# Banded grouped-query attention: query projection, squares and rotation moved ahead within a pipeline step

## What was changed

Within a step, three stages change places and nothing else does. TensorE projects the queries behind the contexts and in front of the scores and the turning (it stood behind both). ScalarE takes the squares of the projected queries in front of the copy of the turned queries. VectorE rotates the projected queries in front of the low half of the turned queries and of the keys. All waits and operands stay as they were.

```diff
--- before.py
+++ after.py
@@ -704,6 +704,16 @@
                                 mm = e.matmul(ctx_b[:, w * 256:(w + 1) * 256], values,
                                               pT[:, u.par, xs, w * 256:(w + 1) * 256], start=(i == 0), stop=(i == 2))
                         mm.then_inc(ctx_done, 1)
+                    u = unit(j, l, PROJ, part)
+                    if u:
+
+                        if u.g == 2:
+                            e.wait_ge(k_rot, u.tile + 1)
+                        elif u.g == 3:
+                            e.wait_ge(q_rot, u.n - 1)
+                        elif not (isinstance(u.n, int) and u.n == 0):
+                            e.wait_ge(q_rot, u.n)
+                        project(e, u, k.wq, slice(u.g * QW, (u.g + 1) * QW), proj_b[1 if u.g == 2 else 0]).then_inc(q_proj, 1)
                     u = unit(j, l, SCORE, part)
                     if u:
 
@@ -736,16 +746,6 @@
                         for h in range(G):
                             mm = e.transpose(turn_b[:, h * P:(h + 1) * P], m1[:, u.g, h * DH:(h + 1) * DH], k.ident[:, :])
                         mm.then_inc(q_turn, 1)
-                    u = unit(j, l, PROJ, part)
-                    if u:
-
-                        if u.g == 2:
-                            e.wait_ge(k_rot, u.tile + 1)
-                        elif u.g == 3:
-                            e.wait_ge(q_rot, u.n - 1)
-                        elif not (isinstance(u.n, int) and u.n == 0):
-                            e.wait_ge(q_rot, u.n)
-                        project(e, u, k.wq, slice(u.g * QW, (u.g + 1) * QW), proj_b[1 if u.g == 2 else 0]).then_inc(q_proj, 1)
                     t = own(j, l, KEYS, part)
                     if t:
 
@@ -803,11 +803,6 @@
 
                         s.wait_ge(ctx_done, u.n + 1)
                         nc.scalar.activation(cT[:, HI], ctx_view, ACT.Copy).then_inc(c_hi, 1)
-                    u = unit(j, l, TURN, part)
-                    if u:
-
-                        s.wait_ge(q_turn, u.n + 1)
-                        nc.scalar.activation(qT[:, HI], turn_view, ACT.Copy).then_inc(q_hi, 1)
                     u = unit(j, l, PROJ, part)
                     if u:
 
@@ -816,6 +811,11 @@
                         for h in range(G):
                             r = nc.scalar.activation(sq[:, u.par, h], bk[:, h * DH:(h + 1) * DH], ACT.Square, accum_out=ss[:, u.g, h:h + 1])
                         r.then_inc(q_sq, 1)
+                    u = unit(j, l, TURN, part)
+                    if u:
+
+                        s.wait_ge(q_turn, u.n + 1)
+                        nc.scalar.activation(qT[:, HI], turn_view, ACT.Copy).then_inc(q_hi, 1)
                     u = unit(j, l, SPLIT, part)
                     if u:
 
@@ -913,6 +913,14 @@
                         v.wait_ge(scored, u.n + 1)
                         nc.vector.tensor_reduce(nmax[:, u.g, :], score_banks[u.par][:, :].rearrange("p (i c) -> p i c", c=P), AX.X, ALU.max,
                                                 negate=True).then_inc(maxed, 1)
+                    u = unit(j, l, PROJ, part)
+                    if u:
+
+                        v.wait_ge(q_sq, u.n + 1)
+                        if not (isinstance(u.n, int) and u.n < 2):
+
+                            v.wait_ge(q_chain, u.n - 1)
+                        rotate(m1[:, u.g], m2[:, u.par], proj_b[1 if u.g == 2 else 0], 0, u.j).then_inc(q_rot, 1)
                     u = unit(j, l, TURN, part)
                     if u:
 
@@ -924,14 +932,6 @@
                         v.wait_ge(k_hi, t.tile + 1)
                         nc.vector.tensor_tensor(own_keys(t, LO), score_banks[(l - SPLIT) % 2][:, :].rearrange("p (h c) -> p h c", h=HKV),
                                                 own_keys(t, HI), ALU.subtract).then_inc(k_lo, 1)
-                    u = unit(j, l, PROJ, part)
-                    if u:
-
-                        v.wait_ge(q_sq, u.n + 1)
-                        if not (isinstance(u.n, int) and u.n < 2):
-
-                            v.wait_ge(q_chain, u.n - 1)
-                        rotate(m1[:, u.g], m2[:, u.par], proj_b[1 if u.g == 2 else 0], 0, u.j).then_inc(q_rot, 1)
                     u = unit(j, l, SCORE, part)
                     if u:
```

## What the kernel has to compute

```python
# x: 2 x 1024 x 256; 16 query heads, 4 key/value heads, head size 128
q, k, v = xn @ Wq.T, xn @ Wk.T, xn @ Wv.T        # split into heads
q, k = rms_norm(q, qn_w), rms_norm(k, kn_w)
q = (q * cos + rotate_half(q) * sin) * Dh ** (-0.5)
k = k * cos + rotate_half(k) * sin
scores = einsum("bhgtd,bhkd->bhgtk", q, k)
mask = (0 <= i - j) & (i - j <= 64)
att = softmax(where(mask, scores, min))
ctx = einsum("bhgtk,bhkd->bhgtd", att, v)
s = ctx @ Wo.T                                   # 2048 -> 256
x = x + s * silu(ffn(xn))
```

## Where the time went without the edit

| | |
|---|---|
| median of 3 runs | 626.58 us (626.01 to 630.57) |
| profiled execution, its own time | 628.12 us |
| its span in the profile | 626.3 us |
| TensorE matmuls busy | 566.2 us, 90% |
| ScalarE busy | 461.7 us, 74% |
| VectorE busy | 424.2 us, 68% |
| GpSimd busy | 369.3 us, 59% |

### One profiled run, no edit

One profiled execution on the slowest core, in us unless ns is written; L12 is line 12 of the kernel. 1 busy time (PEld: TensorE's weight loads), 2 busy tenths in 40 slices (PEclk: granted clock), 3 DMA queues, 4 the chain that ended last, 5 costly groups with the idle time before them and its releaser, 6 DMA issues. The chain is left out here.

```text
span 626.3 us, 13190 instructions
## 1 busy us (share of the span) xinstructions
PE 566.2 (90%) x4160; PEld 374.8 (60%) x4160; DVE 424.2 (68%) x856; ACT 461.7 (74%) x1733; POOL 369.3 (59%) x361
## 2 busy tenths in 40 slices
PE   8979999788899899899899899899898699898985
PEld 3454665556676676676676676676676546464544
DVE  7837745466666666676676776776766567979595
ACT  3737544798898898898888888888888446665644
POOL 3311100578898898898898898898898410011132
PEclk9999999999999999999999999999999899999989
DMA  9996632013244233233233233233233230020203
GB/s 294 219 188 88 68 38 30 9 36 76 52 60 76 50 59 76 50 59 75 50 62 72 50 66 68 50 70 65 50 65 70 51 109 2 2 35 0 35 2 67
DMA packets 96206, 41.39 MB, mean 66 GB/s; under 512 B 83888, under 2 KB 91056, under 8 KB 96048
## 3 DMA queue, kind: packets, MB, share of 16 engines
q1 hardware_dynamic: 91664, 31.05, 23.4%
q0 software_dynamic: 4512, 9.96, 11.2%
HBM read 22.91 MB, written 3.67 MB: 42 GB/s over the span
## 5 line engine op out<-in xcount | busy, mean ns | idle before, releaser
L687 PE MATMUL outb<-wo,cT 128*128 128x256 f16 x768 | 95.5, 275 | 11.0 <-DVE cT L909 10.9
L1026 POOL TENSOR_TENSOR m<-m,l1xn 128x512 f32<-128x512 f32 x64 | 81.4, 1272 | 33.0 <-DVE l1xn L898 33.0
L687 PEld LDWEIGHTS outb<-wo,cT 128*128 128x128 f16 x768 | 74.0, 98 | 33.7 <-DVE cT L909 18.9
L672 PE MATMUL proj<-wq,xnT 128*128 128x512 f16 x384 | 93.4, 379 | 0.7 <-PEq L286 0.6
L817 ACT ACTIVATE sq<-proj 128x128 bf16<-128x128 f32 x256 | 67.4, 278 | 32.9 <-PE proj L672 31.9
L1040 POOL TENSOR_TENSOR hdnT<-pr,hdnT 128x512 f16<-128x512 f32 x64 | 74.2, 1160 | 18.5 <-ACT hdnT L825 17.7
L1050 POOL TENSOR_TENSOR pr<-pr,rden 128x512 f32<-128x512 f32 x64 | 66.8, 1043 | 2.0 <-DVE rden L939 2.0
L1032 POOL TENSOR_TENSOR m<-m,ss 128x512 f32<-128x512 f32 x64 | 66.8, 1043 | 0.4
L894 DVE TENSOR_TENSOR m<-proj,rope 128x512 f32<-128x512 f32 x64 | 43.8, 685 | 24.3 <-ACT sq L817 24.3
L672 PEld LDWEIGHTS proj<-wq,xnT 128*128 (+1 forms) x384 | 37.4, 98 | 32.5 <-issue 0.8
L909 DVE TENSOR_TENSOR cT<-ctxb,cT 128x512 f16<-128x512 f32 x64 | 43.7, 683 | 14.4 <-ACT cT L805 14.4
(11 more groups left out here) (180 smaller groups left out, 1286.7 us busy)
## 6 DMA issues: line engine op xcount, KB each, us to landing
vwin<-vown SPq DMA_DIRECT2D x32, 128.0 KB, 2.6
x_sb<-in_x SPq DMA_DIRECT2D x4, 512.0 KB, 7.4
wq<-in_wq POOLq DMA_DIRECT2D x4, 512.0 KB, 9.5
wo<-in_wo POOLq DMA_DIRECT2D x4, 512.0 KB, 11.1
wf<-in_wf POOLq DMA_DIRECT2D x4, 512.0 KB, 9.8
kT<-kT SPq DMA_DIRECT2D x14, 128.0 KB, 2.8
x<-x_sb SPq DMA_DIRECT2D x3, 512.0 KB, 5.3
x<-y POOLq DMA_DIRECT2D x6, 256.0 KB, 4.7
```

The source lines that it names most:

```text
L672: mm = e.matmul(bk[:, :], k.xnT[:, xs, kd, tokens(u)], w[:, ws, kd, cols], start=(kd == 0 and i == 0), stop=(kd == KD - 1 and i == 2))
L687: mm = e.matmul(out_b[u.b][:, 0:D], cT[:, cs, h].rearrange("p w q -> p (w q)"), k.wo[:, ws, u.g * G + h, :], start=(u.g == 0 and h == 0 an ...
L1026: nc.gpsimd.tensor_tensor(first, first, second, ALU.add).then_inc(chain, 1)
```

## Measured

The kernel now needs 3.8% less time.

The kernel after takes 602.63 us (median of 4 runs, 602.17 to 605.04) against 626.86 us (4 runs, 626.01 to 630.57) for the kernel before: ratio 0.9618, 95% interval 0.9572 to 0.9664. That is 24.2 us less. The profiled execution took 602.52 us, its span is 600.7 us, where the span before was 626.3 us.

A forecast was written before the change was run, and what follows sets the result against it. TensorE was taken to bound the attention stage. (1.1 + 0.4 - 0.3) us x 16 tiles gave about 19 us at best, cut to 14 to 15 us off for ScalarE near its limit: 612 us, range 602 to 623 us.

The forecast's parts named there:

- the best case: Whole kernel: (1.1 + 0.4 - 0.3) x 16 tiles, about 19 us off at best.
- TensorE bounds the stage, and two waits are most of its idle time: Attention stage, 150 to 490 us: TensorE idles only for waits, 12.5 us for keys, 9.4 for cT, about 2 others.
- The projection fills the wait for the keys: Fourth step of a tile: 1.3 us of projection before the scores removes the 1.1 us wait once per tile.
- ScalarE's earlier squares shorten the wait for the contexts: Exponentials and squares of the keys come about 0.4 us earlier, of the 0.58 us the output product waits for cT.
- 0.3 us a tile of new waiting for the low query half: VectorE's low query half now stands behind a rotation of 0.68 + 0.74 us: 0.3 us new wait a tile.
- ScalarE near its limit takes 4 to 5 us of the gain: Attention stage: ScalarE then runs near its own limit, so 14 to 15 us are won, not about 19.
- ScalarE idle nearly only for the query projection: Attention stage before the change: ScalarE, 8 to 9 tenths busy, idles nearly only for the query projection, 29.3 us.
- VectorE's earlier rotation helps by letting GpSimd start earlier: VectorE rotates before the key split, which lets GpSimd start earlier too; no size given.
- The way to the slow side, the low query half holding back the scores: Low query half holds scores 0.5 us in 64 units: +32 us, 644 us; chance of over 1% slower 0.09.

## Review

### Why the prediction was right, and what it sized wrong

The time came out at 602.63 us, 0.6 us inside the fast end of the range of 602 to 623 us, and the gain was 24.2 us where 14 to 15 us were forecast and 19 us were called the best case. The direction and the mechanism held; the sizes did not all hold.

TensorE's waits, in us a tile (four units), are read from start to start of its groups of matmuls, over the 14 regular tiles; without any wait a tile takes 21.39 us. The last three columns have parts of the change only; they ran on a chip on which the kernel before took 629.96 us. Figures are rounded one by one.

| | before | after | VectorE in the old order | TensorE alone in the new order | new order in the fourth step only |
|---|---|---|---|---|---|
| for the low half of the keys | 1.10 | 0 | 0 | 0.38 | 0 |
| for the low half of the contexts | 0.69 | 0.14 | 0.37 | 1.04 | 0.68 |
| for the probabilities that a DMA transposes | 0.22 | 0.10 | 0.38 | 0.12 | 0.15 |
| others | 0.03 | 0 | 0 | 0.21 | 0.01 |
| length of a tile | 23.42 | 21.62 | 22.13 | 23.14 | 22.23 |
| time of the kernel | 626.86 | 602.63 | 607.6 | 626.33 | 611.71 |

- **TensorE bounds the stage, and two waits are most of its idle time: right.** Before, TensorE stood still in front of the scores of each tile's fourth step, until VectorE had written the low half of the keys, and in front of the output product of the third step, until VectorE had written the low half of the contexts. Afterwards the first wait is gone and the second is 0.14 us. This is the main cause of the gain: 1.80 us in each of 14 regular tiles, 25.2 us, of which 1.10 us are the wait for the keys and 0.55 us the wait for the contexts. The rest is 0.12 us of DMA waits, two thirds of it in the first tile, and 0.03 us of others.
- **The projection fills the wait for the keys: right, and its size, 1.1 us a tile, by luck.** TensorE's 1.3 us of projection now run while the keys are copied and subtracted; in the middle of the stage the scores come 0.65 us after the keys are ready. With the new order in the fourth step alone the kernel took 611.71 us. The 1.11 us were the idle time shown in one tile, one of the longest; the mean shown was 12.5 / 13 = 0.96 us. Idle time as shown starts at a modelled end of the work in front and is about 0.16 us short here, and the two errors nearly cancel.
- **ScalarE's earlier squares shorten the wait for the contexts: right in mechanism, 0.4 us taken and 0.55 us found.** The low half of the contexts stands behind the rotation of the keys in VectorE's order, and that rotation waits for ScalarE's squares of the keys, which now come earlier. With TensorE's order alone, and the squares of the queries behind the copy of the turned queries, ScalarE waited 31.0 us for the turn, TensorE's wait for the contexts grew to 1.04 us a tile, and the kernel took 626.33 us, 0.35% below the kernel before. With ScalarE's order added it took 607.6 us. So the squares' place is what turns the filled wait into time.
- **0.3 us a tile of new waiting for the low query half: wrong, it is 0.** The sum took VectorE's four operations (3.5 us) against the 3.25 us from the turn's end to the next scores. In a tile in the middle of the trace the subtraction for the contexts is over when the turn ends, and the maximum ends 0.3 to 0.6 us after it; only the rotation and the split are left. From the second tile on the low query half is ready at least 0.77 us before the scores start.
- **ScalarE near its limit takes 4 to 5 us of the gain: wrong, it takes nothing that shows.** Its busy time rose from 244.72 to 262.43 of 280 us, and with one more square for each of the 64 units it was busy 269.80 of 280 us, with a tile of 21.61 us and a time of 603.25 us (on a chip on which the kernel before took 628.51 us). The prediction also had ScalarE idle nearly only for the query projection (29.3 us); it idled 8.5 us for the turned queries as well.
- **What separates the forecast from the result:** in place of 1.1 + 0.4 - 0.3 = 1.2 us a tile the trace has 1.10 + 0.55 - 0 + 0.15 = 1.80 us, and the 4 to 5 us for ScalarE were not lost. Counting 16 tiles where 14 are regular hides a part of this.
- **VectorE's earlier rotation helps by letting GpSimd start earlier: named, and not given a size.** With VectorE's old order alone put back, GpSimd waited for the rotation as before (18.4 us), the kernel took 607.6 us, and a tile was 0.51 us longer: 0.23 us more for the contexts and 0.28 us more for the transposed probabilities. That GpSimd's start is the path of these waits fits the trace and was not tried by itself.
- **The way to the slow side, the low query half holding back the scores, did not come to pass with TensorE's part in place.** Without it, with only ScalarE and VectorE reordered, the kernel took 658.66 us in a single run: ScalarE waited 54.3 us for projections with the turned queries standing behind them in its order, and TensorE waited 0.7 us a unit for low query halves, keys and exponentials.

A single matmul of 512 columns more for each unit (0.216 us) made the tile 22.25 us and the time 610.43 us (again against 628.51 us before), and no gap was left between TensorE's groups. So TensorE's own work is 22.25 - 0.86 = 21.39 us a tile, and about 0.2 us a tile is left to win by order.

The Trainium skill, in its page "Perfetto Trace Analysis", section "Optimization Strategy", advises to look for the gaps on the engine that sets the time and for the semaphore each gap waits on, and to make those dependencies start sooner or finish faster. The trace agrees for the contexts (their low half comes 0.55 us sooner once ScalarE squares earlier). The gap before the keys closed another way: the engine was given independent work to do in it, 1.3 us of projection.

### What to carry to other kernels

In a software pipeline with a fixed order on each engine, put independent work of the bounding engine between the moment a result is asked for and the moment it is used; price it by the wait it fills, once for each occurrence, and read the wait from start to start, since the idle time that the profile shows left out 0.16 us of each here. Move the consumers on the other engines with it: here the three reorderings are 24 us together, TensorE's alone was worth 0.35%, and the other two without it cost about 30 us. Don't take a deduction for an engine off the path because it is 90% busy (ScalarE at 96% cost nothing here); look at how early its results are, in the timeline, against the moment they are used.

### What was not expected

- ScalarE at 96% busy (269.80 of 280 us) held nothing up, in a loop in which TensorE was busy 279.65 of 280 us. Two engines can both run that close to full in one pipeline with lags of several units.
- A busy share of 99.9% for TensorE's matmuls still held 0.23 us of gaps in a tile of 21.62 us, about 1%, and a share of 93% held 2.03 of 23.42 us, about 9%, since the modelled end of a group reaches into the gap behind it. Starts have to be compared to see them.
- The Trainium skill, "Perfetto Trace Analysis", section "Identifying the Most-Contended Engine", calls matmul busy time a poor measure of how close a kernel is to roofline and names the loads' busy share (with the achieved share of peak) instead. The trace agrees in part: the matmul busy share hid most of the last 1%. But weight loads were busy only 202.59 of 280 us (72%) while the extra matmul showed that TensorE had 1% of room, so the 72% did not tell how near TensorE was to its own pace for this order and these shapes. No run here measures how close to roofline it is.
- 0.86 us of TensorE work added to a tile cost 0.63 us, since 0.23 us of gaps too short to be listed as waits were there to fill: 0.14 us for the low half of the contexts, 0.10 us for the transposed probabilities.
